# One stretch of a two-layer graph-transformer kernel: zero fill moved to GpSimd, 32x32 matmuls spread between large ones

## Chip, cores and metric

The kernel runs on one core of one Trainium2 chip. The metric is the device time of one execution in microseconds (us). Engines are named as in the profile: PE is TensorE (PEld its weight loads), DVE is VectorE, ACT is ScalarE, POOL is GpSimd.

## What is computed

256 nodes with 512 features pass through two blocks. Each block is a graph convolution plus a linear-attention mixer, then a mixture-of-experts feed-forward. All of the change lies in the last feed-forward part, a gated delta-rule recurrence in which each token is sent to two of four experts:

```python
def step(S, x):                       # one token, every expert e, head h
    qt, kt, vt, bt, gt = x
    S = S * jnp.exp(gt)[..., None, None]
    kv = jnp.einsum('bhk,ebhkv->ebhv', kt, S)
    delta = (vt[None] - kv) * bt[..., None]
    S = S + kt[None, :, :, :, None] * delta[..., None, :]
    ot = jnp.einsum('bhk,ebhkv->ebhv', qt * scale, S)
    return (S, ot)
...
core = jnp.einsum('ble,eblhv->blhv', w_full, o)
gate = _silu((h @ Wg).reshape(Bs, Ls, H, DV))
core = core * jax.lax.rsqrt(jnp.mean(core * core, axis=-1, keepdims=True) + 1e-05)
core = core * o_norm_weight * gate
return core.reshape(Bs, Ls, VDIM) @ Wo
```

## The kernel before

The kernel is written by hand, one block of instructions for each engine in the order in which the engine executes them; semaphores order the engines against each other. Nothing is scheduled by a compiler, so what a queue holds is what the code says.

The recurrence is done in chunks. The 512 pairs of token and chosen expert are sorted by expert with a permutation matrix `perm` (a matmul with it gathers rows), and cut into four chunks `c` of 128 pairs; with 8 heads that makes 32 triangular systems of 128 rows (`AT`, transposed). Each has to be inverted, into `XT`. This is done in blocks of 32 rows (`B = 32`), and the stretch that the change touches runs in this order on PE:

1. `gathered` (values): four gathers of 4 matmuls each at L828, `perm` against the high and low part of the values, into `vp` (evicted by ACT, L1183).
2. Turns of the permutation: 8 transposes of 128x128 at L837, evicted by ACT at L1186 into `split`, used much later to bring outputs back to token order.
3. Rows of the diagonal blocks: DVE solves all 128 diagonal blocks of 32x32 row by row in `Xb`, which is tile `T_n` (L1576 and L1578 alternate, semaphore `xrow`), then turns them with one transpose at L1579 into `Xf` (semaphore `xf`). PE turns each solved row `t` with four 32x32 matmuls at L850, rows 0 to 15 into bank 2, rows 16 to 31 into bank 3. ACT and DVE copy them into `XT` (L1196, L1199, L1583, semaphore `xd`).
4. Gate products: the output gate's projection of the first 128 tokens, four matmuls of 128x512 in 32-bit float at L858 (`gate_half`), two ahead of step 5 and two behind it.
5. First product of the 64-row step: 64 matmuls of 32x32 at L871 (32 in each of two halves), evicted by ACT (L1204) and DVE (L1586), semaphores `t32_act` and `t32_dve`.
6. Second product: 96 matmuls of 32x32 at L883 and L884 (48 in each half).
7. The 128-row step: 64x64 products at L526 (`low_product`) and L532 (`high_product`), and then `solve(0)` at L910, with which the sequential pass over the four chunks begins.

`XT` lies in ring slots 0 and 1, which held the weights of two projections before. Its part below the diagonal has to be zero. ACT fills it from a zero tile in three activations at L1191 (semaphore `xt0`), in its queue between step 2's evictions and step 3's. POOL has at this place: `low(1, ...)`, two memsets (L394, L396), `low(3, ...)` (L389, for the low part of the values), then the products at L402, L409 and L419.

A 32-bit matmul is recorded as two matmuls, each with its weight load; so one 32x32 matmul of steps 3, 5 and 6 is four PE instructions.

Of the kernel before, what the change touches and what calls it, by code (L numbers as in the profile page):

```python
# [18 lines left out]
P = 128  # L19
N = 256  # L20
D = 512
NC = N // P
FC = D // P
HEADS = 8
# [12 lines left out]
PC = PAIRS // P  # L37
B = 32
NB = P // B
HC = PC * HEADS  # L40
PAIR_HEADS = HEADS // 2
# [7 lines left out]
ACT = mybir.ActivationFunctionType  # L49
# [19 lines left out]
def build(nc, d_x, d_edge, d_ew, d_w, d_rows, d_cols, d_gw, d_b29, d_ws2, d_out):  # L69
    with ExitStack() as ctx:  # L70
# [16 lines left out]
        S = Sems()  # L87

        bank = [ctx.enter_context(nc.psum_tensor(f"bank{i}", [P, 512], F32)) for i in range(4)]
# [31 lines left out]
        ident = sb("ident", [P, P])  # L121
# [3 lines left out]
        zer = sb("zer", [P, 512], BF16)  # L125
# [3 lines left out]
        split = sb("split", [P, 4, NC * D], F32R)  # L129
# [112 lines left out]

        KP_BANKS = (1, 4, 3, 5, 1, 3, 6, 7)
        VP_BANKS = (6, 7, 6, 7)
        PT_BANKS = (1, 6)
        CROW_BANKS = (3, 6, 7, 3)
        DEC_BANKS = (6, 7)
        Y_BANKS = (2, 5)
# [20 lines left out]
        def block_rows(q):  # L269

            return slice(q * B, (q + 1) * B)
# [7 lines left out]
        def t32_block(qe, g_):  # L279

            ro = slice((qe + 1) * B, (qe + 2) * B)
            return (T32[ro, g_ * HC // 2:(g_ + 1) * HC // 2, :], bank[g_][ro, :].rearrange("p (n s) -> p n s", s=B))
# [3 lines left out]
        def _(g):  # L286
# [99 lines left out]
            def low(part, tile, n):  # L386

                g.wait_ge(S["hi"], n)
                g.tensor_tensor(split[:, part, :], tile[:, :], split[:, part - 1, :].bitcast(F32), ALU.subtract)\  # L389
                    .then_inc(S["lo"], 1)  # L390

            low(1, T_a, 2)
            g.wait_ge(S["adj1_tile"], ET)
            g.memset(Xf[0:B, :, B:2 * B], 0.0).then_inc(S["zeroed"], 1)  # L394
            g.wait_ge(S["lo"], 2)
            g.memset(T_a[:, :], 0.0).then_inc(S["zeroed"], 1)  # L396
            low(3, T_c, 3)

            g.wait_ge(S["dbeta"], 1)
# [23 lines left out]
        def _(pe):  # L423
# [395 lines left out]
                crow_product(j)  # L819
            pe.wait_ge(S["hi"], 3)  # L820
            pe.wait_ge(S["lo"], 3)
            for p in range(PC):
                pe.wait_ge(S["crow"], min(p + 2, 3))
                if p >= 2:
                    pe.wait_ge(S["vp"], p - 1)
                for c in range(NC):
                    for part in range(2):
                        last = mm(bank[VP_BANKS[p]][:, :], perm[:, c, p * P:(p + 1) * P],  # L828
                                  tm2(split[:, 2 + part, :])[:, c, :],
                                  start=(c == 0 and part == 0), stop=(c == NC - 1 and part == 1))  # L830
                last.then_inc(S["vp_ps"], 1)
            pe.wait_ge(S["qk"], HEADS)
            for p in range(PC):
                if p == 2:
                    pe.wait_ge(S["vp"], PC - 1)
                for c in range(NC):
                    last = tp(bank[PT_BANKS[p // 2]][:, (p % 2) * N + c * P:(p % 2) * N + (c + 1) * P],  # L837
                              permf[:, c, p * P:(p + 1) * P], ident[:, :])
                if p % 2:
                    last.then_inc(S["vp_ps"], 1)  # L840

            pe.wait_ge(S["crow"], PAIR_HEADS)
            for t in range(B):
                if t:
                    pe.wait_ge(S["xrow"], t)
                else:
                    pe.wait_ge(S["zeroed"], 1)
                for q in range(NB):
                    r = block_rows(q)
                    last = mm(bank[2 + t // 16][r, (t % 16) * HC:(t % 16 + 1) * HC], Xb[r, t, :], ident[r, r],  # L850
                              start=True, stop=True)
                if t % 16 == 15:
                    last.then_inc(S["xd_ps"], 1)

            def gate_half(ks):

                for k in ks:
                    last = mm(bank[7][:, :], fm(F_a)[:, k, 0:P], wslot(U_DG)[:, k, :], start=(k == 0), stop=(k == FC - 1))  # L858
                return last

            pe.wait_ge(S["vp"], PC)
            weight(U_DG)
            gate_half((0, 1))
            pe.wait_ge(S["xf"], 1)
            pe.wait_ge(S["vp"], PC + 2)
            G = HC // 2
            for g_ in range(2):
                for n in range(G):
# [2 lines left out]
                        last = mm(bank[g_][ro, n * B:(n + 1) * B], AT[re, g_ * G + n, ro], Xf[re, g_ * G + n, 0:B],  # L871
                                  start=True, stop=True)
                last.then_inc(S["t32_ps"], 1)
            gate_half((2, 3)).then_inc(S["dg_ps"], 1)
            pe.wait_ge(S["xd"], 2 * NB)
            for g_ in range(2):
                pe.wait_ge(S["t32_act"], g_ + 1)
                pe.wait_ge(S["t32_dve"], g_ + 1)
                for n in range(G):
                    m = g_ * G + n  # L880
                    for qe in (0, 2):
                        re, ro = slice(qe * B, (qe + 1) * B), slice((qe + 1) * B, (qe + 2) * B)
                        mm(bank[2 + g_][re, n * B:(n + 1) * B], T32[ro, m, :], XT[ro, m, ro], start=True, stop=True)  # L883
                    last = mm(bank[4 + g_][B:2 * B, n * B:(n + 1) * B], XT[B:2 * B, m, B:2 * B], T32[B:2 * B, m, :],  # L884
                              start=True, stop=True)
                last.then_inc(S["x32_ps"], 1)
# [24 lines left out]
                              start=True, stop=True)  # L911
                last.then_inc(S["u_ps"], 1)

            pe.wait_ge(S["xt0"], 1)
            solve(0)
            for c in range(2, PC):
                pe.wait_ge(S["t64"], c + 1)
# [84 lines left out]
        def _(act):  # L1002
# [178 lines left out]
            for p in range(PC):  # L1181
                act.wait_ge(S["vp_ps"], p + 1)
                A(vp[:, p, :], bank[VP_BANKS[p]][:, :], ACT.Copy).then_inc(S["vp"], 1)  # L1183
            for c in range(2):
                act.wait_ge(S["vp_ps"], PC + c + 1)
                A(split[:, 2, c * 512:(c + 1) * 512], bank[PT_BANKS[c]][:, :], ACT.Copy)\  # L1186
                    .then_inc(S["vp"], 1)
            for rows_, cols_ in ((slice(2 * B, P), slice(0, 2 * B)), (slice(B, 2 * B), slice(0, B)),
                                 (slice(3 * B, P), slice(2 * B, 3 * B))):
                n = cols_.stop - cols_.start  # L1190
                ins = A(XT[rows_, :, cols_], zer[rows_, 0:n].rearrange("p (o t) -> p o t", o=1)  # L1191
                        .to_broadcast([rows_.stop - rows_.start, HC, n]), ACT.Copy)
            ins.then_inc(S["xt0"], 1)
            for q in range(NB):
                act.wait_ge(S["xd_ps"], 1)
                A(*diagonal_block(q, 0), ACT.Copy).then_inc(S["xd"], 1)  # L1196
            for q in (1, 3):
                act.wait_ge(S["xd_ps"], 2)
                A(*diagonal_block(q, 1), ACT.Copy).then_inc(S["xd"], 1)  # L1199
            act.wait_ge(S["xf"], 1)  # L1200
            A(Xf[B:2 * B, :, B:2 * B], Xf[B:2 * B, :, 0:B], ACT.Copy).then_inc(S["xf"], 1)
            for g_ in range(2):
                act.wait_ge(S["t32_ps"], g_ + 1)
                A(*t32_block(0, g_), ACT.Copy, scale=-1.0).then_inc(S["t32_act"], 1)  # L1204
            act.wait_ge(S["dg_ps"], 1)
            A(tm(T_d)[:, 0, :], bank[7][:, :], ACT.Copy).then_inc(S["dg"], 1)
            for g_ in range(2):
                act.wait_ge(S["x32_ps"], g_ + 1)
                A(Xf[B:2 * B, g_ * HC // 2:(g_ + 1) * HC // 2, 0:B], bank[4 + g_][B:2 * B, :].rearrange("p (n s) -> p n s", s=B),
                  ACT.Copy).then_inc(S["x21"], 1)  # L1210
# [497 lines left out]
```

## Time and profile before

| what | value |
|---|---|
| median of 3 runs | 332.44 us (332.28 to 337.45) |
| profiled execution, device time | 330.77 us |
| its span, first to last instruction | 329.0 us |
| PE busy | 301.7 us, 92% |
| DVE busy | 197.9 us, 60% |
| ACT busy | 113.7 us, 35% |
| POOL busy | 68.7 us, 21% |
| mean granted PE clock | 0.984 |

The span leaves out 1.8 us around the first and the last instruction. PE's busy time is the time in which it had anything in flight, so it says little on how well PE is used; the gaps and the chain of waits say more.

### The profile page before, as it was taken

How to read it: one execution, taken by the hardware profiler on the slowest of the kernel's cores; microseconds unless marked ns; L12 is line 12 of the kernel's file. 1: busy time of each engine (PE TensorE's matmuls, PEld its weight loads, DVE VectorE, ACT ScalarE, POOL GpSimd, SP SyncE). 2: the span in 40 equal slices, each digit the busy share in tenths (PEclk: the TensorE clock that was granted, in tenths of full speed). 3: DMA queues.
4: the chain of work that ended last, by engine and by line, in shares of the span. 5: the costliest groups of instructions: out<-in, count | busy, mean ns of one | idle time of the engine just before them, and what ended most of it. 6: DMA issues, size and time to landing. Idle time of an engine off the chain costs nothing.

```text
span 329.0 us, 5674 instructions
## 1 busy us (share of the span) xinstructions
PE 301.7 (92%) x2287; PEld 215.4 (65%) x2290; DVE 197.9 (60%) x507; ACT 113.7 (35%) x220; POOL 68.7 (21%) x103
## 2 busy tenths in 40 slices
PE   4499998989999999999999999889899897999986
PEld 3458687566785875457697445467667657999842
DVE  5846777369797868424313226979899933443261
ACT  5273375012020130012222007864049792331240
POOL 4700000010000000000000002859629990000000
PEclk9999999999999999999999999999899996999999
DMA  6999430032404220024200000000000000000001
GB/s 190 427 375 420 174 127 2 0 128 102 155 0 161 96 90 39 20 110 143 112 2 0 0 0 3 1 0 2 2 2 0 3 4 4 2 3 0 2 0 64
DMA packets 4156, 24.38 MB, mean 74 GB/s; under 512 B 857, under 2 KB 985, under 8 KB 1442
## 3 DMA queue, kind: packets, MB, share of 16 engines
q1 hardware_dynamic: 4130, 24.02, 19.6%
q8 instruction: 18, 0.29, 0.4%
q14 instruction: 8, 0.07, 0.1%
HBM read 23.50 MB, written 0.52 MB: 73 GB/s over the span
## 4 chain that ended last, share of the span: by engine, by line
PE 75%; DVE 13%; issue 4%; POOL 4%; ACT 2%; DMA 1%; SPq 0%; DVEq 0%; POOLq 0%; ACTq 0%
PE bank L464 15%; PE bank L548 8%; PE bank L478 6%; PE wide L478 4%; DVE ring L1554 3%; PE bank L910 2%; PE wide L599 2%; PE wide L464 2%; PE bank L676 2%; PE bank L673 2%; PE bank L526 1%; PE bank L926 1%; PE bank L725 1%; PE bank L828 1%; PE wide L786 1%
## 5 line engine op out<-in xcount | busy, mean ns | idle before, releaser
L464 PE MATMUL bank<-ring,F_a 128*128 128x512 f32 x112 | 51.6, 607 | 0.7 <-ACT F_a L1026 0.4
L548 PE MATMUL bank<-split 128*128 128x256 f32 x168 | 28.6, 320 | 9.1 <-ACT split L1035 4.9
L464 PEld LDWEIGHTS bank<-ring,F_a 128*128 128x128 f32 x112 | 21.2, 195 | 23.8 <-issue 22.7
L310 POOL TENSOR_TENSOR rstd<-mv,mhalf 128x1 f32<-128x1 f32 x12 | 6.6, 553 | 132.5 <-DVE mv L1258 132.1
L548 PEld LDWEIGHTS bank<-split 128*128 128x128 f32 x168 | 24.0, 209 | 13.2 <-DVE split L1346 8.2
L1026 ACT ACTIVATE F_a<-bank 128x512 f32<-128x512 f32 x8 | 4.8, 597 | 53.2 <-PE bank L442 50.4
L1035 ACT ACTIVATE split<-dst,ewl 128x256 fp32r<-128x256 bf16 x34 | 15.9, 500 | 1.0 <-DVE dst L1344 0.8
L548 PE MATMUL bank<-many 128*128 128x256 f32 x104 | 15.4, 296 | 0.0
L548 PEld LDWEIGHTS bank<-many 128*128 128x128 f32 x104 | 13.2, 191 | 1.7 <-issue 1.7
L478 PE MATMUL bank<-F_b,ring 128*128 128x256 f32 x64 | 14.3, 382 | 0.0
L478 PE MATMUL wide<-F_a,ring 128*128 128x256 f32 x64 | 14.3, 379 | 0.0
L1344 DVE TENSOR_SCALAR dst<-iota_b,edge_f 128x256 bf16<-128x256 bf16 x34 | 10.3, 302 | 6.6 <-ACT split L1035 6.3
L464 PE MATMUL bank<-ring,F_c 128*128 128x512 f32 x32 | 14.1, 592 | 0.0
L478 PEld LDWEIGHTS wide<-F_a,ring 128*128 128x128 f32 x64 | 12.0, 190 | 2.0 <-issue 0.5
L478 PEld LDWEIGHTS bank<-F_b,ring 128*128 128x128 f32 x64 | 12.0, 190 | 2.0 <-ACT F_b L1020 0.5
L1576 DVE TENSOR_TENSOR bank<-wide,T_n 128x31 f32<-128x31 f32 (+15 forms) x31 | 10.8, 349 | 1.8 <-issue 0.7
L1346 DVE TENSOR_SCALAR split<-iota_b,edge_f 128x256 fp32r<-128x256 bf16 x34 | 11.8, 347 | 0.0
L1578 DVE TENSOR_TENSOR T_n<-T_n,bank 128x31 f32<-128x31 f32 (+15 forms) x31 | 10.5, 339 | 1.1
L464 PE MATMUL wide<-ring,F_a 128*128 128x512 f32 x24 | 11.0, 599 | 0.0
L1361 DVE TENSOR_SCALAR many<-iota_b,edge_f,ewl 128x256 fp32r<-128x256 bf16 x26 | 10.7, 413 | 0.0
L1359 DVE TENSOR_SCALAR many<-iota_b,edge_f,ewh 128x256 fp32r<-128x256 bf16 x26 | 10.7, 413 | 0.0
L464 PEld LDWEIGHTS bank<-ring,F_c 128*128 128x128 f32 x32 | 6.1, 190 | 6.8 <-issue 6.2
(371 smaller groups left out, 635.9 us busy)
## 6 DMA issues: line engine op xcount, KB each, us to landing
ring<-in_weights SPq DMA_DIRECT2D x20, 1024.0 KB, 5.1
rows<-in_rows SPq DMA_DIRECT2D x1, 1548.0 KB, 15.7
xs<-in_x SPq DMA_DIRECT2D x1, 512.0 KB, 4.1
out<-xs SPq DMA_DIRECT2D x2, 256.0 KB, 2.0
gw<-in_gw SPq DMA_DIRECT2D x1, 184.0 KB, 15.8
ws<-in_ws SPq DMA_DIRECT2D x1, 128.0 KB
edge_i<-in_edges SPq DMA_DIRECT2D x1, 34.0 KB, 1.8
ew<-in_edge_weights SPq DMA_DIRECT2D x1, 34.0 KB, 1.9
```

What stands on the lines that cost most here:

```text
L310: g.tensor_tensor((rstd2 if n == 1 else rstd)[:, c, :], mv[:, c, 1:2], mhalf[:, 0:1], ALU.pow)\
L464: last = mm(b[:, :], act[:, k, c * P:(c + 1) * P], wslot(u)[:, k, :], start=(k == 0), stop=(k == FC - 1))
L478: last = mm((b0, b1)[o // 2][:, (o % 2) * N:(o % 2 + 1) * N], wslot(u)[:, k, o * P:(o + 1) * P], act[:, k, :], start=(k == 0), stop=(k == ...
L548: last = mm(bank[b][:, c * N:(c + 1) * N], held[:, 0, c * P:(c + 1) * P], held[:, 1 + part, :], start=False, stop=False, skip_group_check= ...
L1035: A(few[:, t % BUFS, 2, :], dst1[:, t % DST, :], ACT.Copy, scale=ewl[:, 0, t:t + 1])\
L1344: V.tensor_scalar(dst1[:, t % DST, :], iota_b[:, :], edge_f[:, 1, t:t + 1], None, ALU.is_equal)\
L1346: ins = V.tensor_scalar(few[:, t % BUFS, 0, :], iota_b[:, :], edge_f[:, 0, t:t + 1], None, ALU.is_equal)
L1359: V.tensor_scalar(held[:, 1, :], iota_b[:, :], edge_f[:, 1, t:t + 1], ewh[:, 1, t:t + 1].bitcast(F32), ALU.is_equal, ALU.mult)
L1361: V.tensor_scalar(held[:, 2, :], iota_b[:, :], edge_f[:, 1, t:t + 1], ewl[:, 1, t:t + 1], ALU.is_equal, ALU.mult).then_inc(S["oh1"], 1)
L1554: signal(V.tensor_tensor_scan(MT[:, h, :], bank[DEC_BANKS[h % 2]][:, :], MT[:, h, :], 0.0, ALU.mult, ALU.add), "scan", h + 1)
L1576: link(V.tensor_tensor(part, Ab[:, s_ + 1:B, s_:s_ + 1].to_broadcast([P, rest, w_]), Xb[:, s_:s_ + 1, 0:w_].to_broadcast([P, rest, w_]), A ...
L1578: signal(V.tensor_tensor(Xb[:, s_ + 1:B, 0:w_], Xb[:, s_ + 1:B, 0:w_], part, ALU.subtract), "xrow", s_ + 1)
```

## The change

Three edits and one change of banks, all in the stretch above:

- The zero fill of `XT` leaves ACT and is done by six POOL memsets in two halves (`below_blocks`). They stand between the memset of `T_a` and `low(3, ...)`, the second half behind a wait for the last use of ring slot 1.
- The rows of the diagonal blocks are turned by a function `solved_rows`: rows 0 to 15 four at a time behind each value gather, rows 16 to 31 behind the last gather. The turns of the permutation now come behind the last row and use banks 4 and 5 in place of 1 and 6. The wait for all eight score tiles (`qk`) stands ahead of the first gather.
- The four gate matmuls are issued singly: ahead of the first half of step 5, behind each of its halves, and ahead of the second half of step 6.
- On ACT the diagonal copies come ahead of the permutation's evictions, and the copy of `Xf` behind those of step 5; its consumers wait for `xf` at 2.

```diff
-        PT_BANKS = (1, 6)
+        PT_BANKS = (4, 5)
...
+            def below_blocks(n, done):
+
+                for q in (1, 3):
+                    g.memset(XT[block_rows(q), n, (q - 1) * B:q * B], 0.0).then_inc(S["xt0"], 1)
+                g.wait_ge(S["xt0"], done - 1)
+                g.memset(XT[2 * B:P, n, 0:2 * B], 0.0).then_inc(S["xt0"], 1)
+                g.wait_ge(S["xt0"], done)
...
             g.memset(T_a[:, :], 0.0).then_inc(S["zeroed"], 1)
+            g.wait_ge(S["zeroed"], 3)
+            g.wait_ge(S["dk_ps"], NC)
+            below_blocks(slice(0, HC // 2), 3)
+            g.wait_ge(S["dv_ps"], NC)
+            below_blocks(slice(HC // 2, HC), 6)
             low(3, T_c, 3)
...
+            pe.wait_ge(S["qk"], HEADS)
             for p in range(PC):
...
                 last.then_inc(S["vp_ps"], 1)
-            pe.wait_ge(S["qk"], HEADS)
+                solved_rows(range(4 * p, 4 * p + 4))
+            pe.wait_ge(S["crow"], PAIR_HEADS)
+            solved_rows(range(16, B))
+            pe.wait_ge(S["vp"], PC - 1)
             for p in range(PC):
...
-            gate_half((0, 1))
+            gate_half((0,))
             pe.wait_ge(S["xf"], 1)
-            pe.wait_ge(S["vp"], PC + 2)
...
                 last.then_inc(S["t32_ps"], 1)
-            gate_half((2, 3)).then_inc(S["dg_ps"], 1)
+                gate_half((1 + g_,))
             pe.wait_ge(S["xd"], 2 * NB)
+            pe.wait_ge(S["vp"], PC + 2)
             for g_ in range(2):
+                if g_:
+                    gate_half((3,)).then_inc(S["dg_ps"], 1)
...
-            pe.wait_ge(S["xt0"], 1)
+            pe.wait_ge(S["xt0"], 6)
             solve(0)
...
-            for rows_, cols_ in ((slice(2 * B, P), slice(0, 2 * B)), (slice(B, 2 * B), slice(0, B)),
-                                 (slice(3 * B, P), slice(2 * B, 3 * B))):
-                n = cols_.stop - cols_.start
-                ins = A(XT[rows_, :, cols_], zer[rows_, 0:n].rearrange("p (o t) -> p o t", o=1)
-                        .to_broadcast([rows_.stop - rows_.start, HC, n]), ACT.Copy)
-            ins.then_inc(S["xt0"], 1)
```

On PE from the first value gather to the start of step 6, before (a row is one instruction or a run of equal ones; `T_n` is `Xb`, `ring` holds weights, `AT` and `XT`, and `wide` is banks 4 and 5):

```order
L828 MATMUL bank6<-split,perm 128x512 x4
L828 MATMUL bank7<-split,perm 128x512 x4
L828 MATMUL bank6<-split,perm 128x512 x4
L828 MATMUL bank7<-split,perm 128x512 x4
L837 MATMUL bank1<-ident,perm 128x128 x4
L837 MATMUL bank6<-ident,perm 128x128 x4
L850 MATMUL bank2<-ident,T_n 32x32 x64
L850 MATMUL bank3<-ident,T_n 32x32 x64
L858 MATMUL bank7<-ring,F_a 128x512 x2
L871 MATMUL bank0<-Xf,ring 32x32 x32
L871 MATMUL bank1<-Xf,ring 32x32 x32
L858 MATMUL bank7<-ring,F_a 128x512 x2
```

The same place of PE's queue in the changed kernel, from the second gather on (its line 857 is 828 before, 845 is 850, 867 is 837, 875 is 858, 887 is 871, 902 is 883):

```order
L857 MATMUL bank7<-split,perm 128x512 x4
L845 MATMUL bank2<-ident,T_n 32x32 x16
L857 MATMUL bank6<-split,perm 128x512 x4
L845 MATMUL bank2<-ident,T_n 32x32 x16
L857 MATMUL bank7<-split,perm 128x512 x4
L845 MATMUL bank2<-ident,T_n 32x32 x16
L845 MATMUL bank3<-ident,T_n 32x32 x64
L867 MATMUL wide<-ident,perm 128x128 x8
L875 MATMUL bank7<-ring,F_a 128x512
L887 MATMUL bank0<-Xf,ring 32x32 x32
L875 MATMUL bank7<-ring,F_a 128x512
L887 MATMUL bank1<-Xf,ring 32x32 x32
```

The 128 row matmuls have moved ahead of the transposes, half of them between the gathers, and the gate matmuls stand one by one.

On ACT, from the permutation's evictions to the first copy after step 6, before, with the semaphores waited for:

```order
L1186 ACTIVATE split<-bank1 128x512 [waits s_vp_ps]
L1186 ACTIVATE split<-bank6 128x512 [waits s_vp_ps]
L1191 ACTIVATE ring<-zer 64x32x64
L1191 ACTIVATE ring<-zer 32x32x32 x2
L1196 ACTIVATE ring<-bank2 32x32x16 [waits s_xd_ps] x4
L1199 ACTIVATE ring<-bank3 32x32x16 [waits s_xd_ps] x2
L1201 ACTIVATE Xf<-Xf 32x32x32 [waits s_xf]
L1204 ACTIVATE F_b<-bank0 32x512 [waits s_t32_ps]
L1204 ACTIVATE F_b<-bank1 32x512 [waits s_t32_ps]
L1206 ACTIVATE T_d<-bank7 128x512 [waits s_dg_ps]
L1209 ACTIVATE Xf<-wide 32x16x32 [waits s_x32_ps] x2
```

And in the changed kernel:

```order
L1205 ACTIVATE ring<-bank2 32x32x16 [waits s_xd_ps] x4
L1208 ACTIVATE ring<-bank3 32x32x16 [waits s_xd_ps] x2
L1211 ACTIVATE split<-wide 128x512 [waits s_vp_ps] x2
L1215 ACTIVATE F_b<-bank0 32x512 [waits s_t32_ps]
L1215 ACTIVATE F_b<-bank1 32x512 [waits s_t32_ps]
L1217 ACTIVATE Xf<-Xf 32x32x32 [waits s_xf]
L1219 ACTIVATE T_d<-bank7 128x512 [waits s_dg_ps]
L1223 ACTIVATE Xf<-wide 32x16x32 [waits s_x32_ps,s_xf]
```

The three fills are gone, and the evictions for step 5 have moved ahead of the copy of `Xf`.

## Rows read from the trace of the kernel before

**Rows 1.** The page: its first line, and the instruction queue of part 3.

```profile
span 329.0 us, 5674 instructions
...
q8 instruction: 18, 0.29, 0.4%
```

**Rows 2.** Chain that ended last, 255 to 284 us: start, us, what.

```profile
255.44 4.01 PE bank L828 x16
259.45 0.87 PE bank L837 x8
260.32 1.31 PE bank L850 x88
261.64 1.06 issue
262.69 1.17 PE bank L850 x76
263.87 1.91 PE bank L858 x4
...
266.07 2.09 PE bank L871 x119
268.15 1.91 PE bank L858 x4
270.07 0.53 issue
...
272.36 2.04 issue
...
281.86 1.95 PE bank L910 x16
```

**Rows 3.** Busy time by stretch; the last three columns are granted clock, DMA, GB/s.

```profile
core 0: us, PE busy (x) PEld busy (x) DVE busy (x) ACT busy (x) POOL busy (x), PEclk, DMA share, GB/s
262.60:272.30 9.70, 9.04 (x382) 6.24 (x382) 3.58 (x6) 9.01 (x14) 8.77 (x9) 1.00 0.02 5
...
274.30:275.58 1.28, 1.19 (x61) 1.15 (x60) 0.00 (x0) 0.00 (x0) 0.00 (x0) 0.50 0.05 13
275.58:281.80 6.22, 6.22 (x102) 6.11 (x96) 2.05 (x3) 2.37 (x4) 0.00 (x0) 0.59 0.01 3
236.30:239.80 3.50, 3.50 (x69) 2.33 (x64) 2.52 (x11) 0.00 (x0) 0.00 (x0) 0.51 0.00 0
```

**Rows 4.** DMA, 256 to 276 us in 40 slices of 0.5 us; all packets are instructions.

```profile
GB/s 0 0 0 0 0 0 0 0 33 0 0 0 0 0 0 33 0 0 0 0 0 0 33 0 0 0 0 0 0 0 0 33 0 0 0 0 0 0 0 33
...
q8 instruction: 5, 0.08, 1.5%
```

**Rows 5.** Instructions of ACT in order of time: start, duration, what.

```profile
242.36 0.60 ACT L1117 ACTIVATE T_c<-bank 128x512 f32<-128x512 f32 x1 [9.24 <-PE bank L464]
...
252.34 0.61 ACT L1175 ACTIVATE ctxs<-bank 128x512 f32<-128x512 f32 x1
...
261.08 4.04 ACT L1191 ACTIVATE ring<-zer 64x2048 f32<-64x2048 bf16 x3
265.15 2.43 ACT L1196 ACTIVATE ring<-bank 32x512 f32<-32x512 f32 x4
...
269.91 1.07 ACT L1204 ACTIVATE F_b<-bank 32x512 f32<-32x512 f32 x2
```

**Rows 6.** Instructions of DVE in order of time: end of the row solve.

```profile
260.93 0.19 DVE L1578 TENSOR_TENSOR T_n<-T_n,bank 128x31 f32<-128x31 f32 x1
261.15 2.02 DVE L1579 STREAM_TRANSPOSE Xf<-T_n 128x1024 f32<-128x1024 f32 x1
```

**Rows 7.** Instructions of POOL in order of time.

```profile
234.95 0.94 POOL L396 MEMSET T_a<- 128x1024 f32 x1
244.13 2.40 POOL L389 TENSOR_TENSOR split<-T_c,split 128x1024 fp32r<-128x1024 f32 x1 [8.24 <-ACT split L1014]
247.31 4.05 POOL L402 TENSOR_TENSOR kd<-kd,dbeta 128x512 f32<-128x512 f32 x4 [0.78 <-ACT kd L1172]
```

More of the change, by code:

```diff
@@ L821, in _, with solved_rows @@
             pe.wait_ge(S["lo"], 3)
+            def solved_rows(ts):
+                for t in ts:
+                    if t:
+                        pe.wait_ge(S["xrow"], t)
+                    else:
+                        pe.wait_ge(S["zeroed"], 1)
+                    for q in range(NB):
+                        r = block_rows(q)
+                        last = mm(bank[2 + t // 16][r, (t % 16) * HC:(t % 16 + 1) * HC], Xb[r, t, :], ident[r, r],
+                                  start=True, stop=True)
+                    if t % 16 == 15:
+                        last.then_inc(S["xd_ps"], 1)
+            pe.wait_ge(S["qk"], HEADS)
             for p in range(PC):
@@ L831, in _ @@
                 last.then_inc(S["vp_ps"], 1)
-            pe.wait_ge(S["qk"], HEADS)
+                solved_rows(range(4 * p, 4 * p + 4))
+            pe.wait_ge(S["crow"], PAIR_HEADS)
+            solved_rows(range(16, B))
+            pe.wait_ge(S["vp"], PC - 1)
             for p in range(PC):
-                if p == 2:
-                    pe.wait_ge(S["vp"], PC - 1)
                 for c in range(NC):
@@ L840, in _ @@
                     last.then_inc(S["vp_ps"], 1)
[L842 to L853, printed above, removed]
             def gate_half(ks):
@@ L1183, in _ @@
                 A(vp[:, p, :], bank[VP_BANKS[p]][:, :], ACT.Copy).then_inc(S["vp"], 1)
[L1184 to L1187, printed above, removed]
-            for rows_, cols_ in ((slice(2 * B, P), slice(0, 2 * B)), (slice(B, 2 * B), slice(0, B)),
-                                 (slice(3 * B, P), slice(2 * B, 3 * B))):
-                n = cols_.stop - cols_.start
-                ins = A(XT[rows_, :, cols_], zer[rows_, 0:n].rearrange("p (o t) -> p o t", o=1)
-                        .to_broadcast([rows_.stop - rows_.start, HC, n]), ACT.Copy)
-            ins.then_inc(S["xt0"], 1)
             for q in range(NB):
@@ L1199, in _ @@
                 A(*diagonal_block(q, 1), ACT.Copy).then_inc(S["xd"], 1)
-            act.wait_ge(S["xf"], 1)
-            A(Xf[B:2 * B, :, B:2 * B], Xf[B:2 * B, :, 0:B], ACT.Copy).then_inc(S["xf"], 1)
+            for c in range(2):
+                act.wait_ge(S["vp_ps"], PC + c + 1)
+                A(split[:, 2, c * 512:(c + 1) * 512], bank[PT_BANKS[c]][:, :], ACT.Copy)\
+                    .then_inc(S["vp"], 1)
             for g_ in range(2):
@@ L1204, in _ @@
                 A(*t32_block(0, g_), ACT.Copy, scale=-1.0).then_inc(S["t32_act"], 1)
+            act.wait_ge(S["xf"], 1)
+            A(Xf[B:2 * B, :, B:2 * B], Xf[B:2 * B, :, 0:B], ACT.Copy).then_inc(S["xf"], 1)
             act.wait_ge(S["dg_ps"], 1)
             A(tm(T_d)[:, 0, :], bank[7][:, :], ACT.Copy).then_inc(S["dg"], 1)
+            act.wait_ge(S["xf"], 2)
             for g_ in range(2):
```

## Prediction

> **What bounds the kernel now.** I read the page first: PE has work in flight nearly all the time, so a gain has to come from PE's path in the changed stretch. Then the chain of waits for 255 to 284 us [rows 2]. It runs on PE alone, from the first value gather (255.44) to solve(0) (281.86), with three gaps put down to "issue": 1.06 us inside the row turns, 0.53 us ahead of step 6, 2.04 us inside step 6. The first and third have no engine as releaser and lie in the middle of a run of equal 32x32 matmuls that wait for nothing.
>
> Why they are there shows when the DMA view is laid beside it [rows 4]: the only traffic is instruction packets, in slices 8, 15, 22, 31 and 39, that is at about 260.0, 263.5, 267.0, 271.5 and 275.5 us. The page counts 18 such packets for 0.29 MB, 16 KB each [rows 1]. Between the end of the first gap and the start of the third PE executed 382 matmuls and 382 weight loads [rows 3], 764 instructions and a few that only wait: three packets' worth at some 255 each. So both gaps lie at the end of a packet. One 32x32 matmul is four instructions, a packet only 64 of them, and while PE is starved packets start 3.5 us apart (slices 8, 15, 22). 128 row matmuls are executed in 1.31 + 1.17 = 2.5 us [rows 2], two packets' worth, which arrive in 7. A 128x512 gate matmul is four instructions too, but takes 1.91 / 2 = 0.96 us.
>
> The Trainium skill (Runtime: NRT & Kernel Launch, "Instruction fetch mechanics") says that instructions come in blocks of 16 KiB, 256 of them; the packet size here agrees. The same section calls the crossing mostly hidden, since the sequencer dispatches more slowly than the store fills; by that these two gaps would not be fetches and regrouping would move nothing. That would leave about the time of rival 2 below.
>
> The second cost is the clock. The 2.04 us gap, with the 32x32 matmuls around it, is followed by 274.30 to 275.58 at 0.50 of the clock and by 275.58 to 281.80 at 0.59 [rows 3]: 1.2 GHz for most of the 64x64 products, where before the gap it was 1.00, 2.4 GHz.
>
> **Part 1, zero fill to POOL.** ACT loses 4.04 us between 261.08 and 265.15 [rows 5]. Before, that made the diagonal copies start at 265.15 and the evictions of step 5 at 269.91, and so caused the 0.53 us gap at 270.07. On POOL the price is bounded by its memset of 128x1024: 0.94 us [rows 7]. Each half has two fills of 512 elements per partition and one of 1024: 0.5 + 0.5 + 0.94, about 1.9 us; were POOL as slow on strided rows as in a subtraction of the same size, 2.40 us per 1024, it would be 4.8 us. The first half begins when T_a is zero (235.9) and is done at 237.8, or 240.7 at worst, in POOL's idle time of 8.24 us [rows 7]. The second waits for slot 1's last use, the projection that also starts the chain towards 244.13; it ends just before ACT starts on its result at 242.36 [rows 5]. So it ends at 244.2, and low(3) starts 0.1 us late. Queued behind it is L402, which did not start before 247.31 because of ACT, 0.78 us after low(3)'s end: covered. At the worst price low(3) ends at 249.5 and L402 is 2.2 us late; low(3) is needed by the value gathers only at 255.44. I take zero.
>
> **Part 2, rows between gathers.** Work is the same: gathers 4.01, rows 1.31 + 1.17, transposes 0.87 [rows 2]. DVE's last row ends at 261.12 and its transpose at 263.17 [rows 6]. Rows 0 to 15 were solved long before the gathers, so PE waits for none of them. Gathers with 16 rows' worth between them end at about 255.44 + 4.01 + 1.24 = 260.7, the other rows at 261.9 (row 31 is there at 261.12), the transposes at 262.8. The wait for qk ahead of the first gather costs nothing, as the last of those tiles is evicted at 252.95 [rows 5]. What is gained is at the packets: the one that held PE at 261.64 begins to be fetched when the packet before it is entered, now after the first gather (about 256.7, in place of 260.3), and 3.5 us later is 260.2. PE enters it at about 260.8, in the second half of the rows. That gap, 1.06 us, goes.
>
> **Part 3, gate matmuls singly.** 0.96 us each [rows 2]. Ahead: 262.8 to 263.7, by which time xf (263.17) is there. Step 5, half of 2.09: to 264.8; gate to 265.7; second half to 266.8; gate to 267.7. ACT is then free for the evictions of step 5: it has four diagonal copies (2.43) after the last value eviction at about 261.0, two more (1.2), two permutation evictions (1.1) and reaches them at 265.7, done 266.3; so step 6 doesn't wait for ACT, and the 0.53 us goes. Step 6 at full clock is the 1.76 us from 270.60 to 272.36 plus half of the 1.28 us at half clock [rows 2, 3], 2.4 in all: first half 1.2, to 268.9; gate to 269.9; second half. The packet boundary of the third gap is the same number of instructions on, some 40 matmuls into that second half, so at about 270.4. PE entered the last unheld packet at 260.8; three packets further, at 3.5 us each, is 271.3. So of the 2.04 us some 0.9 stay, and 0.65 us of work follow: step 6 ends at 272.0, where it ended at 275.6. **Gain 3.6 us.** If packets need not wait for each other in this way, it is 271.1: gain 4.5.
>
> **The clock behind it.** With 0.9 us of gap in place of 2.04 and a gate matmul on either side, I expect the clock to stay at 2.4 GHz, as it did across the first gap of 1.06 us: from 262.60 it is 1.00 [rows 3]. Then the products from 275.68 to 281.86 cost their 6.22 us times 0.59, 3.7 us. ACT's and DVE's evictions between them (0.6 to 1.4 us, from step 6 to the second pair of products) fit in the first 1.8 us. **Gain 2.4 to 2.5 us.**
>
> Behind solve(0) nothing is touched, and PE's chain goes on at once, so the shift carries to the end. Sum: 3.6 + 2.4 = 6.0 us. Against the profiled execution, 330.77 us (span 329.0), that is 324.8; the median of the runs is 1.7 us above the profiled one, and 332.44 - 6.0 = **326.4 us**, 1.8% less. 2% is 6.65 us, about what a measurement of this kernel can tell from no change. The likeliest case has its own range of 325.0 to 328.0: gain 7.4 if the last gap goes as well and the slower runs held somewhat more low clock than the profiled one, 4.4 if switching between large and small matmuls costs 0.2 us at each of eight places.
>
> **Rivals.**
> 1. The clock falls all the same. For it: it was 0.51 from 236.30 to 239.80 too [rows 3], around a run of 32x32 matmuls, so such work barely keeps it up. Against: 262.60 to 272.30 held 1.00 with the same mix. Then only the first term stays: 332.44 - 3.6 = 328.8.
> 2. The gaps belong to the small matmuls and not to the fetch, so 3.1 us of them return wherever those stand, and the clock falls. Only ACT's 0.53 us is saved: 331.9. Against it speaks the count of three packets between the two gaps.
> 3. Slower: the mixing of 32x32 work with the gathers costs the clock early. In the old order the gathers are dense to 259.45. If the clock is at half from 262 on, the 0.87 + 3.82 + 2.09 + 2.4 = 9.2 us of work to the end of step 6 cost 9.2 more while the packet gap of 0.9 is covered, which takes its end to 280.3, and the 64x64 products run 7.3: solve(0) at 287.6, 5.8 us late, 338.2. It decides from the point where the clock falls before about 266; with a later fall the first gain outweighs it.
> 4. No packet holds PE at all, and unprofiled runs, 1.7 us longer than the profiled one, were losing more to low clock than it: 4.5 + 2.4 + 0.8 (half of that 1.7), 324.7.
>
> **Chances.** Forecast 60%, rival 1 15%, rival 2 9%, rival 3 4%, rival 4 12%. The range 324.2 to 330.0 takes in the forecast, rivals 1 and 4 with the bounds of the packet term, and leaves out some 17%. Faster by over 2% (below 325.8) is rival 4 and about two fifths of the forecast's 60%: 36%. Slower by over 2% needs rival 3 with a bit more: 3%. The rest, 61%, is within 2%.
>
> **What would show it.** In the profile after: no gap in the rows; a gap under 1.2 us in the second half of step 6, 0.9 if the packet count holds; step 6 over 3 to 4.5 us earlier; granted clock 1.00 between step 6 and solve(0), and that stretch 3.7 to 4 us long; POOL's L402 at 247.3. I am wrong if the clock there is still 0.5, or if gaps of 1 to 2 us stand at new places between the halves of step 5 and the rows.

## The result, and the profile after

| | before | after |
|---|---|---|
| median, this pair of 20 runs each | 335.18 us (330.88 to 337.45) | 328.45 us (326.84 to 333.39) |
| ratio after/before | | 0.9864, 95% interval 0.9828 to 0.9900 |
| forecast | | 326.4 us (324.2 to 330.0), ratio 0.982 |
| span of the profiled execution | 329.0 us | 325.4 us |

The timed runs of both kernels fall into two groups some 4 us apart; the ratio is meant to compare the lower ones, but also counts four runs of before and one of after from the upper, and without these five the means are 331.75 us (nine runs) and 327.81 us (twelve), 3.9 us apart. The profile read here is from the experiment `again`, the same kernel (327.12 us, ratio 0.9898 there, interval 0.9852 to 0.9943), as the first profile of the changed kernel is of a run of 332.43 us.

The changed kernel is 1.36% faster by the ratio, 4.5 us of 332, with both ends of the interval on the same side. I had given "within 2%" the largest chance, and so had forecast a change that a measurement of this kernel would hardly tell from none; twenty runs told it plainly. The forecast gain of 6.0 us (ratio 0.982) is just outside the interval. In the profiles it is 329.0 - 325.4 = 3.6 us.

The chain of waits of the changed kernel, as [rows 2]:

```profile
251.87 3.62 PE bank L805 x8
255.49 1.13 PE bank L857 x4
256.62 0.48 PE bank L845 x32
257.10 2.00 PE bank L857 x4
259.10 0.58 PE bank L845 x32
259.69 1.37 PE bank L857 x4
261.05 0.38 PE bank L845 x32
261.44 1.13 PE bank L857 x4
262.57 1.51 PE bank L845 x99
264.08 1.02 PE wide L867 x8
265.10 0.86 PE bank L875 x2
265.96 0.30 PE bank L887 x10
266.26 0.17 issue
266.44 1.04 PE bank L887 x53
267.48 1.05 PE bank L875 x2
268.53 1.13 PE bank L887 x64
269.66 1.05 PE bank L875 x2
...
271.85 1.05 PE bank L875 x2
...
273.41 0.07 issue
...
274.32 2.10 PE bank L539 x33
...
278.27 1.93 PE bank L929 x16
```

The three gaps of [rows 2], 3.6 us together, are down to 0.17 and 0.07 us. But the stretch from the first gather to the end of step 6 went only from 20.2 us (255.44 to 275.6) to 18.8 us (255.49 to 274.3). The second and third pieces of gathers show part of why: 2.00 and 1.37 us where the others take 1.13. Busy time by stretch of the same kernel, with the columns of [rows 3]:

```profile
255.49:264.08 8.59, 8.59 (x274) 6.13 (x274) 7.30 (x19) 3.84 (x7) 8.59 (x9) 0.80 0.01 4
256.70:260.20 3.50, 3.50 (x70) 2.45 (x64) 3.16 (x11) 1.15 (x2) 3.50 (x4) 0.51 0.02 5
274.32:278.27 3.95, 3.95 (x98) 3.88 (x97) 2.05 (x3) 2.37 (x4) 0.00 (x0) 1.00 0.02 4
```

From 256.7 to 260.2 us, in the middle of the gathers, the granted clock was 0.51, that is 1.2 GHz, where in the profile of before it was 1.00. Behind step 6 it stayed at 1.00, and the 64x64 products took 3.95 us in place of 6.2.

POOL, in order of time, as [rows 7]:

```profile
236.16 1.09 POOL L395 MEMSET ring<- 32x512 f32 x2
237.31 0.95 POOL L397 MEMSET ring<- 64x1024 f32 x1
242.50 1.09 POOL L395 MEMSET ring<- 32x512 f32 x2 [4.23 <-PE bank L477]
243.65 0.96 POOL L397 MEMSET ring<- 64x1024 f32 x1
244.69 2.39 POOL L389 TENSOR_TENSOR split<-T_c,split 128x1024 fp32r<-128x1024 f32 x1
```

Each half costs 2.0 us, and low(3) starts at 244.69 in place of 244.13.

### The profile page after: what moved, and what is told of

Read it like the earlier page. It is cut to its first block, busy times and chain, and to the rows that moved or that the text cites. A ratio compares the mean times of both kernels' runs of the same rounds, so it can differ in the third digit from the quotient of the medians.

```text
span 330.7 us, 5682 instructions
## 1 busy us (share of the span) xinstructions
PE 305.7 (92%) x2287; PEld 215.6 (65%) x2290; DVE 197.9 (60%) x507; ACT 109.7 (33%) x217; POOL 72.6 (22%) x109
## 4 chain that ended last, share of the span: by engine, by line
PE 76%; DVE 13%; POOL 3%; issue 3%; ACT 2%; DMA 1%; SPq 0%; DVEq 0%; POOLq 0%; ACTq 0%
PE bank L477 16%; PE bank L561 8%; PE bank L491 6%; PE wide L491 4%; DVE ring L1568 3%; PE bank L929 2%; PE wide L612 2%; PE wide L477 2%; PE bank L689 2%; PE bank L686 2%; PE bank L857 2%; PE bank L805 2%; PE bank L945 1%; PE bank L875 1%; PE bank L738 1%
## 5 line engine op out<-in xcount | busy, mean ns | idle before, releaser
L477 PE MATMUL bank<-ring,F_a 128*128 128x512 f32 x112 | 53.1, 622 | 0.7 <-ACT F_a L1045 0.4
L343 POOL TENSOR_TENSOR deg<-deg,mhalf 128x2 f32<-128x2 f32 x1 | 0.7, 707 | 46.1 <-DVE deg L1408 46.1
```

The costliest lines, as they stand in the source:

```text
L477: last = mm(b[:, :], act[:, k, c * P:(c + 1) * P], wslot(u)[:, k, :], start=(k == 0), stop=(k == FC - 1))
```

## Experiments

Ratios are to the kernel before, timed beside each. Kernels were timed on several chips, so medians are compared only where the text says that the chip is the same. Those whose labels begin with `full_` share one edit, shown at full_rows. Theory A and theory B are those of the expectation of the run in question.

**The same kernel again.**

> The changed kernel once more, for a profile in which the clock is not already low at the value gathers (in the first profile it was at 1.2 GHz from 255.2 to 262.0 us). Theory A (the prediction's steps hold, only the clock behind step 6 was judged wrongly): from the first gather to the end of step 6 some 16.5 us, gap in step 6 of 0.9 us, and part of the 64x64 products still at 1.2 GHz; span about 326. Theory B (switching between large and small matmuls costs time): over 17.5 us for the same stretch with the clock at 2.4 GHz throughout it.

Measured: ratio 0.9898. The stretch took 18.8 us with the clock at 0.80 over its first 8.6 us, so neither theory's number was met as written. What it left open, how much of the 2.2 us too many is clock and how much is switching, is taken up below.

**Each part alone.**

> Before with part 1 alone: the zero fill on POOL, all else as before. Theory A (packets hold PE, ACT's fill is only behind the gap of 0.53 us): that gap goes but the packet gap behind it grows by about as much, 0 to 0.5 us faster. Theory B (ACT's late evictions are the main cost, the gaps named issue are a side effect): 2 to 4 us faster.

> The changed kernel with the zero fill back on ACT (ahead of the diagonal copies) and the gate matmuls in pairs as before: part 2 alone. Theory A: the first packet gap of 1.06 us goes, but ACT now reaches the evictions of step 5 late again, and the gap in step 6 stays near 2 us; 0.5 to 2 us faster. Theory B (only all three together do anything): no difference.

> Before with part 3 alone: the four gate matmuls singly. Theory A: the packets in step 6 come no sooner, but 0.96 us of the 2.04 us gap is now filled by the last gate matmul, and the clock behind it may hold: 1 to 3 us faster. Theory B (the gap belongs to the small matmuls): no difference, the gaps only move.

zero_only is the kernel before with `below_blocks` and its calls on POOL and without ACT's three fills. gates_only is the kernel before with the gate matmuls placed as in the diff. rows_only is the changed kernel with this edit (the wait for `xt0` ahead of solve(0) goes back to 1 as well):

```diff
-            below_blocks(slice(0, HC // 2), 3)
-            below_blocks(slice(HC // 2, HC), 6)
...
+            for rows_, cols_ in ((slice(2 * B, P), slice(0, 2 * B)), (slice(B, 2 * B), slice(0, B)),
+                                 (slice(3 * B, P), slice(2 * B, 3 * B))):
...
+            ins.then_inc(S["xt0"], 1)
...
-            gate_half((0,))
+            gate_half((0, 1))
...
+            gate_half((2, 3)).then_inc(S["dg_ps"], 1)
```

The fills are on ACT behind the value evictions.

| | ratio | 95% interval |
|---|---|---|
| zero_only | 0.9944 | 0.9905 to 0.9984 |
| gates_only | 0.9954 | 0.9900 to 1.0007 |
| rows_only | 1.0111 | 1.0049 to 1.0173 |

The chain of waits of zero_only in the stretch:

```profile
261.88 1.18 issue
...
266.39 0.32 issue
...
272.22 1.62 issue
```

ACT's gap of 0.53 us is gone; the gap in step 6 is 1.62 in place of 2.04 us and the clock falls behind it as before. The other two have grown, to 1.18 from 1.06 us and to 0.32 from 0.05 us (265.78 + 0.24 to 266.07 in [rows 2]). Together the gaps are 3.1 us in place of 3.7, so the one that theory A had grow did not, and half a microsecond was saved. The 0.56% in the timed runs is more than the profile shows (328.7 against 329.0 us), but the near end of its interval, 0.16%, is theory A's 0.5 us; theory B's 2 to 4 us is not excluded by the times alone.

gates_only has its gap in step 6 at 0.88 us with a gate matmul of 1.06 us ahead of it, and its 64x64 products run at full clock: 279.86 to 283.94 in the chain, 4.1 us. Theory A holds for that place. But a gap of 0.84 us stands inside step 5, where one gate matmul fewer is ahead of it, so that the gaps sum to 3.0 us in place of 3.7. The whole profile is no faster: the clock was at 0.51 from 255.5 to 262.4 us, and the decay products took 4.94 us and the gathers 5.79. In time nothing is shown: the interval takes in 1, and the twelve runs reach from 328.8 to 339.7 us.

rows_only shows what the zero fill on ACT costs once the rows are early. Its chain leaves PE:

```profile
265.38 0.60 ACT vp L1187
266.00 1.91 ACT ring L1191
267.92 1.06 ACT ring L1191
268.98 1.05 ACT ring L1191
270.06 0.59 ACT ring L1196
...
273.74 1.09 ACT split L1202 x2
274.85 0.60 ACT F_b L1206
```

The permutation's evictions, now behind fills and diagonal copies, push the first eviction of step 5 to 274.85. PE waits, a gap of 2.04 us follows in step 6, and the clock is low from 278.9 to 299.4. Both theories missed: part 2 alone is a loss of 1.1%. The parts don't add up (-0.6, -0.5, +1.1 against -1.4% together). The chain suggests that part 1 pays mostly through part 2; a kernel with these two and without part 3 was not run, so that is not shown.

**Are the gaps packets?**

> The changed kernel with each of the row turns 16 to 31 done twice, the second writing the same values: 64 more 32x32 matmuls, 256 instructions, one packet more. Theory A (packets at least 3.5 us apart): from the first gather to the end of step 6 some 3 us more (3.5 less what little slack there is). Theory B (work alone counts): 1.2 us more, as 128 recorded matmuls took 1.2 us.

> The changed kernel with one more dense 128x512 matmul in 32-bit float in the second half of step 6, at the place where a packet is entered; its result is not used, so it computes nothing of the output. Theory A (packets 3.5 us apart hold PE there): it fills up to 0.9 us in which PE would stand, so it costs little, 0 to 0.5 us, and keeps the clock up behind step 6. Theory B (the gap is not a matter of packets): 1.0 us slower.

```diff
-                    for q in range(NB):
+                    for q in range(NB) if t < 16 else 2 * list(range(NB)):
```

rows_twice has that in `solved_rows`; gap_dense adds in step 6:

```diff
+                    if g_ and n == 12:
+                        mm(bank[0][:, :], fm(F_a)[:, 0, 0:P], wslot(U_DG)[:, 0, :], start=True, stop=True)
```

rows_twice: ratio 1.0068 (1.0016 to 1.0120). Its chain, and its DMA from 256 to 276 us in slices of 0.5 us:

```profile
261.70 1.68 PE bank L845 x109
263.38 2.24 issue
265.62 1.36 PE bank L845 x74
```

```profile
GB/s 0 33 0 0 0 0 0 0 0 0 0 0 0 33 0 0 0 0 0 0 0 33 0 0 0 0 0 0 33 0 0 0 0 0 0 0 33 0 0 0
```

One packet's worth of more row turns brings back a gap of 2.24 us in the middle of a run that waits for nothing. From the first gather (254.62) to the 64x64 products (278.12) it takes 23.5 us, 4.7 more than `again`. Some 1.4 of that is a second fall of the clock, 266.2 to 269.6, over the transposes and a gate matmul (1.90 and 1.28 us in place of 1.02 and 0.86); the other 3.3 are theory A's, not the 1.2 of the work.

gap_dense: ratio 0.9936 (0.9889 to 0.9984), and a gap of 0.07 us in step 6. There was none to fill in the profile of `again` either, also 0.07 us, so the filler cost its microsecond: 19.7 us from the first gather (256.15) to the 64x64 products (275.86). That the gathers at low clock had let the packets catch up doesn't explain it: in the first profile of the changed kernel the gathers took longer still (8.85 us from the first to the end of the rows, in place of 8.59), and it has a gap of 0.89 us at this place. Why the gap is there in one execution and not in another stays open. The test is repeated below with the clock held up.

**What drops the clock over the gathers?** In `again` the fall at 256.7 came 1.2 us behind the four decay products at L805, each 8 rows by 128 columns, 3.6 us in a row:

```profile
251.80 3.70 PE L805 MATMUL bank<-cT,spread 8*128 8x512 f32 x8
```

In the first profile of the changed kernel it began inside them:

```profile
253.08 5.00 PE bank L805 x8
```

> The changed kernel with the four decay products, which have 8 rows and so leave most of the array idle, put one ahead of each value gather in place of all four ahead of the first; all use bank 3. Theory A (the four in a row are what drops the clock at 255 to 262 us): granted clock 1.00 over the gathers, all runs close together, median 325 to 326.5. Theory B (mixing 32x32 matmuls with the gathers drops it): no change in the clock or worse, and up to 1.5 us slower by waits for bank 3.

> The kernel before with the same edit. Theory A: its slower group of runs (335 to 336 us beside 331 to 332.5) vanishes; median 331 or less. Theory B: the two groups stay as they are, since in this kernel nothing small stands between the gathers.

```diff
-        CROW_BANKS = (3, 6, 7, 3)
+        CROW_BANKS = (3, 3, 3, 3)
...
             for p in range(PC):
+                if p:
+                    pe.wait_ge(S["crow"], p)
+                crow_product(p)
...
```

The rest of the edit takes out the loop that issued all four ahead of the gathers, and has ACT evict a decay product and a value gather in turn.

Ratios 0.9971 (0.9894 to 1.0048) and 1.0233 (1.0125 to 1.0341). In the profiles the low clock lasted longer. In crow_mix it stayed at 0.50 until 272.6, 3 us behind the end of the last product:

```profile
255.90:272.60 16.70, 16.70 (x194) 8.62 (x198) 7.63 (x20) 5.07 (x9) 16.70 (x16) 0.50 0.01 1
```

crow_before, with no 32x32 matmuls between its gathers, did it too (0.50 from 256.5 to 266.7). So theory B's mixing isn't needed for the fall, and theory A's cure was wrong. Two things weaken these runs as a test. With the edit PE waits for ACT's copies of all eight score tiles ahead of the first decay product, and there it stood still for 1.29 us in both kernels; that gap can have helped to drop the clock. And crow_mix's profile is of one of its longer runs: its twelve reach from 328.06 to 337.30 us, and the run of 328.26 us has a mean clock of 0.993, against 0.959 in the profiled one.

> The changed kernel with the four decay products taken over 128 rows in place of 8: the 120 added rows hold zeros on both sides, so the sums are the same and a product still streams 512 columns. Theory A (products that use 8 rows let the clock fall, and this, not the change, is what took 1.7 to 3.4 us out of the gathers): 1.00 granted from 252 to 262 us, gathers 1.1 us each, the slower group of runs gone, median 325 to 326.5. Theory B (mixing rows of 32x32 between gathers lets it fall, or it falls by chance): both groups as before, median near 328.

> The kernel before with the decay products over 128 rows. Theory A: its group of 335 to 336 us vanishes and nothing else changes, median 331 to 332. The change measured between full_before and full_rows is then free of that group: 4.5 to 6 us. Theory B: both groups stay.

> full_rows beside the changed kernel. Theory A: no run above 330 us. Theory B: some at 332 to 333, as many as in the changed kernel.

> The changed kernel, on the same chip as the next two. Theory A (the clock over the gathers is what it lacks against the forecast): 1 to 2 us slower than full_rows in the middle of its runs, and with some runs at 332 to 333 us. Theory B: no difference from full_rows.

```diff
-        spread = sb("spread", [E0 + 1, FC, P])
+        spread = sb("spread", [P, FC, P])
...
-        cT = sb("cT", [HEADS, PAIRS])
+        cT = sb("cT", [P, PAIRS])
...
+            link(g.memset(cT[:, :], 0.0))
...
-                mm(bank[CROW_BANKS[j]][:, :], spread[0:HEADS, j, :], cT[:, :], start=True, stop=True)
+                mm(bank[CROW_BANKS[j]][:, :], spread[:, j, :], cT[:, :], start=True, stop=True)
```

| | ratio | 95% interval | median, range |
|---|---|---|---|
| full_rows | 0.9826 | 0.9769 to 0.9883 | 328.78 (326.89 to 329.45) |
| full_rows_b | 0.9826 | 0.9793 to 0.9860 | 325.83 (325.35 to 326.91) |
| again_b, same chip as full_rows_b | 0.9891 | 0.9845 to 0.9937 | 328.25 (327.02 to 332.61) |
| full_before | 0.9910 | 0.9866 to 0.9953 | 331.77 (330.20 to 336.52) |

The ratios of full_rows, full_before, full_gap and full_unmixed are from one chip and look better than they are: seven of the twelve runs of before that they count are at 335.6 to 336.3 us, the other five at 331.8 to 332.7. To those five alone they are 0.988, 0.997, 0.986 and 0.986.

The same product, with zeros in 120 more rows, takes the same 3.63 us, and the clock behind it stayed up. This is full_rows_b from the decay products to solve(0), in four stretches:

```profile
251.60:255.10 3.50, 3.50 (x9) 1.59 (x10) 3.22 (x9) 2.80 (x6) 3.50 (x4) 1.00 0.01 2
255.14:262.10 6.96, 6.96 (x274) 4.96 (x272) 6.34 (x19) 3.81 (x7) 6.96 (x6) 1.00 0.02 5
262.13:272.66 10.53, 9.91 (x337) 6.57 (x338) 4.79 (x7) 7.06 (x12) 8.90 (x10) 1.00 0.01 3
272.66:276.99 4.33, 4.16 (x98) 4.01 (x97) 2.05 (x3) 2.42 (x5) 0.00 (x0) 1.00 0.02 4
```

None of the six profiles of `full_` kernels has a low clock between 252 and 262 us; of the eleven profiles with the eight-row products, counting those of before, the changed kernel, `again` and again_b, nine have one that begins in these products or in the gathers. None of the 12 runs of full_rows is above 329.5 us, nor any of full_gap and full_unmixed, where nine of the changed kernel's 32 are above 331; one of full_turns' six is at 334.2.

The nine and the six differ in one thing more. Long before the stretch, PE has a gap of 3.5 to 4.5 us ahead of 14 to 15 us in every profile, and behind it the clock falls in some executions and not in others (columns as in [rows 3]):

```profile
10.00:22.00 12.00, 7.76 (x30) 5.21 (x30) 6.44 (x16) 5.72 (x14) 4.76 (x17) 1.00 1.02 398
10.00:22.00 12.00, 7.77 (x28) 5.22 (x29) 6.42 (x17) 5.72 (x14) 4.99 (x17) 0.86 1.01 383
10.00:22.00 12.00, 7.62 (x23) 4.82 (x23) 6.42 (x15) 5.71 (x14) 5.24 (x18) 0.72 1.00 387
```

These are before, `again` and full_rows. All nine profiles with a low clock at the gathers have this early fall too; before and zero_only, the two without it, held the clock with eight rows as well. Of the six `full_` profiles only full_rows and full_unmixed have the early fall. So the comparison that counts is nine of nine against none of two, which speaks for the rows, but on two profiles. What decides in an execution whether the clock falls is not shown.

On one chip full_rows is 2.4 us faster than the changed kernel (325.83 against 328.25), though the two intervals overlap; in the two profiles 1.7 us of the difference lie ahead of the decay products (they start at 251.51 and at 253.22), behind an early fall in again_b. On the other chip, where the changed kernel wasn't run, its 0.988 to the five runs is no better than the changed kernel's 0.988 to 0.990 elsewhere, counted likewise. What the zeros are worth in time is therefore between nothing and 2.4 us, apart from the long runs that they seem to remove.

full_before keeps runs up to 336.5 us: theory A's vanishing was only half right. Its profile is of such a run (336.44 us) and has the clock at 1.00 over the gathers and then, behind a gap of 2.31 us in step 6, at 0.50 for 20 us:

```profile
274.00:294.00 20.00, 19.63 (x224) 19.21 (x224) 4.94 (x8) 4.18 (x7) 0.00 (x0) 0.50 0.01 2
```

So in this stretch the kernel before had two places at which it could lose its clock, and the change shortened the gap at the second. Between full_before and full_rows lie 3.0 us of medians, less than the 4.5 to 6 expected.

**The packet gap and the mixing, with the clock held up.**

> full_rows with the dense matmul of gap_dense in the second half of step 6 as well (its result is not used). Theory A (without the low clock PE reaches step 6 earlier and a packet holds it there some 0.9 us, as the prediction said): within 0.3 us of full_rows, since it fills that gap. Theory B (no packet gap there): 1 us slower than full_rows.

> full_rows with the four gathers in a row and all 32 row turns behind them, the transposes still last, the rest as changed. Theory A (the mixing only serves to enter packets earlier): a packet gap of about 1 us returns inside the rows, less 0.4 to 0.6 us of switching saved: 0.3 to 1 us slower than full_rows. Theory B (switching costs more than the packets): faster than full_rows.

> full_rows with real work in the packet gap: the eight transposes of the permutation moved into the second half of step 6, banks 0 and 1, evicted by ACT between the two copies behind step 6. Theory A (a packet holds PE there once the work ahead of it shrinks, and dense work there keeps the clock up): solve(0) 0.3 to 1 us earlier than in full_rows when the clock holds, no fall behind step 6 in the profile, 0.5 to 1.5 us faster in the median. Theory B (the evictions now lie on the path of the 64x64 products and cost as much): no difference or slower.

full_gap has the filler of gap_dense. full_unmixed:

```diff
                 last.then_inc(S["vp_ps"], 1)
-                solved_rows(range(4 * p, 4 * p + 4))
             pe.wait_ge(S["crow"], PAIR_HEADS)
-            solved_rows(range(16, B))
+            solved_rows(range(B))
```

full_turns moves the transposes of L867 to `if g_ and n == 12: turns()` in step 6, with banks 0 and 1, and their evictions on ACT between the copies at L1223.

| | ratio | 95% interval | first gather to 64x64 products | from there to solve(0) |
|---|---|---|---|---|
| full_rows | 0.9826 | 0.9769 to 0.9883 | 17.4 us | 5.5 us |
| full_rows_b | 0.9826 | 0.9793 to 0.9860 | 17.5 us | 4.3 us |
| full_gap | 0.9801 | 0.9748 to 0.9855 | 18.9 us | 3.9 us |
| full_unmixed | 0.9798 | 0.9737 to 0.9859 | 18.7 us | 4.1 us |
| full_turns | 0.9867 | 0.9829 to 0.9905 | 18.3 us | 4.1 us |

The gap that the prediction computed for step 6 is there once the gathers run at full clock: 0.62 us in full_rows_b, 0.34 in full_rows. The filler of full_gap didn't fill it: its gap of 0.34 us is at 271.99 and the filler stands behind that, at 272.93. Up to the 64x64 products it took 1.5 us more than full_rows, and these then held their clock, where in full_rows' profile they fell to 0.69; the time stayed the same within the intervals. Whether dense work set ahead of the boundary would gain there was not run. full_unmixed, with the rows in one run again, shows both packet gaps:

```profile
260.83 1.38 PE bank L846 x92
262.21 1.25 issue
263.46 1.11 PE bank L846 x72
...
273.98 0.89 issue
```

It is 1.3 us longer than full_rows up to the 64x64 products in the profile and no slower in the timed runs (327.88 against 328.78 us on one chip). Theory A's 0.3 to 1 us isn't to be seen in these intervals; for mixing rows between gathers nothing in the timed runs speaks. full_turns neither gained nor clearly lost: the first boundary it then meets is the one inside step 5 (0.78 us of gap there), the one in step 6 (0.26 us, at 271.42) comes ahead of the moved transposes (272.18), and it is no faster than full_rows_b on the same chip.

## Why the prediction came out as it did

- **Part 1, zero fill.** Price of a half on POOL 2.0 us against 1.9 forecast, low(3) 0.56 us later against 0.1, the products of L402 from 247.37 against 247.3: free, as said. ACT began to evict step 5's first half at 267.87, 2.2 us later than forecast and 0.4 us behind the end of that product, but still ahead of step 6 (270.72), so the 0.53 us went.
- **Part 2, rows.** The packet gap of 1.06 us went, by the mechanism given. The step that failed is its sum, "gathers with 16 rows' worth between them end at about 260.7, the other rows at 261.9": they ended at 264.08. Of the 2.1 us, 1.7 are clock, 3.4 us at 0.51 (8.59 us times 0.80 is 6.9 at full clock, where 6.5 was forecast). Rival 3 had a low clock early in the stretch, with 4% and over a much longer time, and laid it to the mixing. The runs show that it falls without mixing (gates_only, crow_before), and point to the four eight-row decay products ahead of the gathers, work that the change doesn't touch; with the early fall beside it, that cause is likely and not shown. I had looked at [rows 3] for a stretch of low clock elsewhere in the kernel, but took 1.00 over the gathers for a property of the kernel and not of one execution.
- **Switching.** Left out of the sum and put only into the range, at 0.2 us in eight places. full_rows_b, at full clock throughout this stretch, gives it: later gathers 1.13 us against 0.94 for the first, a group of 16 row turns 0.38 against 0.31, transposes 1.02 against 0.87, gate matmuls 1.05 against 0.96, the first one 0.86; the last 80 row turns in one run, rows 12 to 31, cost nothing more (1.51 against 1.55 us). With steps 5 and 6 its pieces sum to 16.9 us. The same work of full_before, whose decay products also have 128 rows, is 15.7 us at full clock: 1.2 us for switching, a fifth of the forecast gain. The forecast's own pieces sum to 15.7 us too, but by an error: step 5 is 0.24 + 2.09 us in [rows 2] with 0.05 between, and the prediction took only the 2.09; with it, before has 16.0 us.
- **Part 3 and the packets.** 0.9 us of gap were forecast in step 6: 0.07 in `again`, 0.89 in the first profile of the same kernel, 0.62 and 0.34 in full_rows' two profiles, 0.89 in full_unmixed. The term is of the right kind, but its size differs by 0.8 us between two executions of one kernel. rows_twice shows the packet term by itself: 3.3 us for 256 instructions whose work is 1.2. The section "Instruction fetch mechanics" of the Trainium skill (Runtime: NRT & Kernel Launch) calls the cost of crossing a block mostly hidden; in this case's traces it was not, with gaps of 1.06 and 2.04 us before and 2.24 us in rows_twice. Rival 2, in which 3.1 us of gaps return, is excluded by the 0.24 us in `again`.
- **The clock behind step 6.** Forecast to hold, the products in 3.7 us: 3.95 in `again`, gain 2.2 against 2.4. But it is no sure thing: in full_rows' first profile it fell there with a gap of 0.34 us only, and in its second it did not.
- **Sum.** 3.6 + 2.4 = 6.0 forecast; 1.4 + 2.2 = 3.6 in the profiles, 4.5 by the ratio, 3.9 without the five runs named under the result. That the profile had no gap in step 6, where 0.9 us was forecast, hid part of the two terms that were too small. The time lay in the range and the sign had been argued for, but the largest chance stood on "within 2%" as no more than noise, and that was wrong about what a measurement can tell: 20 runs give 0.4% to either side.

full_rows' two medians, 328.78 and 325.83 us, differ by 0.9%, and its two profiles by 3.2 us: 2.2 us of that lie ahead of the decay products (they start at 253.69 and at 251.51), behind the early fall, and 1.0 us between there and solve(0), all of it behind step 6. That the two ratios are equal comes from the runs of before counted on the first chip.

What stays open: what makes the clock fall in one execution and not in another, and what part of zero_only's 0.56% its profile doesn't show.

## What to carry to other kernels

Where "issue" gaps stand inside a run of equal tiny matmuls, count the instructions between them and lay the instruction packets beside them; if they fit, dense work set ahead of a boundary shortens its gap (gates_only: 0.88 us in place of 2.04, though 0.84 us then stood where that work was taken away) and more tiny work costs far more than its duration. Price every switch between tiny and large matmuls (here up to 0.2 us each) before splitting work into single pieces. One profile shows one course of the clock: before counting on 1.00 over a stretch, look for products ahead of it that use few rows, and try them over the full array with zeros if that costs nothing; here it took no longer, and gave between nothing and 2.4 us.

## What the runs showed of the hardware

- A product of 8 rows by 128 columns and one of 128 rows take the same 3.63 us for four of 128x512, but at or behind the first the clock fell in nine of eleven profiles and behind the second in none of six. Among profiles with an early fall, between 12 and 20 us, it is nine of nine against none of two.
- With such products spread between dense ones, and a gap of 1.29 us ahead of the first, the low clock lasted longer (17 us in crow_mix's profile, 10 in crow_before's), not shorter.
- Where PE was held, packets of about 256 instructions started 3.5 us apart; the same number of row-turn instructions executes in 1.2 us.
- A dense matmul in 32-bit float behind a run of 32x32 ones takes 1.05 us where two in a row take 0.96 each.
- The same gap of PE, 4.0 us at 11 to 15 us, is followed by full clock in the profile of before and by a mean of 0.86 from 10 to 22 us in that of `again`.
